# Operand split on ScalarE and VectorE from PSUM, scatters behind the query block copies, loops over four slots

## The chip, the cores and the metric

The kernel runs on one core of one Trainium2 chip. The metric is the device time of one execution in microseconds (us), lower is better. The engines are TensorE (PE in profile rows; PEld is its weight load), VectorE (DVE), ScalarE (ACT), GpSimd (POOL) and SyncE (SP); a "q" behind a name is the engine's own instruction stream that issues DMAs or handles registers.

## What is computed

One layer with cross attention and then a mixture of experts, over 64 sequences of 128 tokens of width 128, each with a context of 120 rows. Cut to what matters:

```
x = x + xattn(layernorm(x), ctx)          # 16 heads of width 8, softmax over 120 keys, Wo and bias
h = layernorm(x)
probs = softmax(h @ Wr.T)                 # 8 experts, the top 2 are kept
x = x + sum over the 2 of prob_e * (gelu(h @ W1[e] + b1[e]) @ W2[e] + b2[e])
```

## The kernel before

Everything stands in one function, `moe_attention`, with one instruction stream per engine written out by hand and semaphores between them. It has two phases.

**Phase one, the slots.** The 64 sequences are 32 chunks of two (`NCH`). A loop body called a slot runs on every engine; `slots` (L236) calls it for s = -2 to 3 written out, for 4 to 27 in a hardware loop of two slots per turn, and for 28 to 33 written out. In slot s the engines work on different chunks at once: attention scores and weighting of chunk s (`by_key`, `weigh`), projections and the row maxima of chunk s+1 (`project`, `by_query`, `best`), the transposes of chunk s+2 to come, the layer norm of chunk s+3, and routing, positions and scatter of chunks s-1 and s-2. A slot on TensorE has eight steps t = 0 to 7.

The parts that the change touches:

- **The transposed operand.** In step t = 1 TensorE transposes the normalised x and the context of chunk s+2 into the PSUM bank `small[1]` (L1202, L1204). ScalarE copies it to SBUF, `xcT` (L1003, in its step t = 2, ahead of the exponentials of t = 3). GpSimd then splits it into a high part `xcTh` (L478) and a rest `xcTl` (L480), both fp32r, which the projections of the next slot read (L1098 to L1100). The values matmul (L1114) reads `xcT` itself.
- **The position matmuls.** Five small matmuls (L1220 to L1223) count how many tokens go to each expert ahead of each token. They write the same bank `small[1]` and so wait until it was copied away. They stand in step t = 2. VectorE reads them at L669 (`position(0)`), between its first and second row maximum.
- **The row maxima.** VectorE reduces eight score tiles per slot (`best(u)`, L606), which TensorE makes in `by_query(c, u)` (L1138) into three PSUM banks in turn: by_query(3) and those after it wait until best(u-3) has freed the bank. Between the maxima VectorE runs a chain of tiny operations for the reciprocal square root (`newton`, L616 to L626).
- **The scatter.** The normalised rows of a chunk lie in `rows`, positions in `posi` (two buffers each). GpSimd doubles the rows (L494 to L497, chunk s-1) and at the end of slot s issues four indirect DMAs (L504, 128 rows each) for chunk s-2, once VectorE has made the positions (L685).
- **The queue of SP.** It issues in each slot the loads of x and ctx, the block copies `kb<-ks` and `qb<-qs` (L347, four DMAs each) and, after a wait for the query block copies, two DMAs that put the negated maxima into `qb` (L353).
- In eight slots (0, 1 and 28 to 33, `WSLOTS`) GpSimd also splits the weights of one expert (L486, L488), and SP loads and saves them.

**Phase two, the tiles.** 39 tiles of 512 rows go through their expert (`tiles`, L246, a loop of two tiles per turn), results are scattered, and a last pass adds them up.

In the rows of the GpSimd part, the splitting of the operand and the scatter read:

```
g.tensor_scalar(xcTh[k][:, :], xcT[k][:, :], 1.0, 0.0, ALU.mult, ALU.add).then_inc(hi_done, 1)
alone(pool, hi_done, c.count(1, 1))
g.tensor_tensor(xcTl[k][:, :], xcT[k][:, :], xcTh[k][:, :], ALU.subtract).then_inc(hl_done, 1)
```

## Time and profile before

| | us |
| --- | --- |
| median of the 3 runs | 1067.65 |
| lowest and highest of them | 1066.93 and 1073.15 |
| the profiled execution, its own time | 1071.43 |
| its span, first to last instruction | 1069.7 |

The mean granted TensorE clock of the profiled execution was 0.926 of full speed. All rows below are from this execution; their times are us from the start of the span. Between a span and an execution's own time lie 1.73 us outside of the profile's instructions.

How to read the views: a timeline row is start, length, engine, line, operation, output<-input, shapes and count, and in square brackets the idle time before it with what ended it. A group row has after the bar the busy time, the mean ns of one, and the idle time before with its releaser. The chain of waits is followed backwards from the last instruction, so what stands in it set the end.

### The profile page before, as it was taken

To read this page: it belongs to the slowest core of one execution; us is meant where nothing else is said; L and a number is where in the kernel's file an instruction comes from. 1 tells how busy PE (TensorE), PEld (TensorE's weight loads), DVE (VectorE), ACT (ScalarE), POOL (GpSimd) and SP (SyncE) were. 2 spreads that over 40 slices of the span, in tenths; PEclk is the share of its full clock that TensorE was granted. 3 is DMA by queue.
4 is the path that set the end of the run, shared out by engine and by line. 5 is a ranking of instruction groups with operands and counts; after the bars stand their busy time and mean duration, and the time that the engine had idled before them with its cause. 6 is when DMAs were issued, how large, how long until landed. Compare 5 with 4: busy or idle time off the path is not lost.

```text
span 1069.7 us, 23998 instructions
## 1 busy us (share of the span) xinstructions
PE 828.8 (77%) x5926; PEld 582.5 (54%) x5926; DVE 778.5 (73%) x2536; ACT 540.1 (50%) x1001; POOL 488.1 (46%) x705
## 2 busy tenths in 40 slices
PE   0587989898989989898988888059888888888700
PEld 0455565665656666565656554037666666666500
DVE  8865888888898888889888876626565666565535
ACT  1144555454555555455555543047667676777500
POOL 6222334353433434343433544605667666767620
PEclk9888999999999999999999986569999999999955
DMA  1234324232333324233333444456566666656359
GB/s 46 53 105 128 94 74 105 60 102 74 98 79 79 98 64 106 67 98 79 88 89 83 140 129 132 157 183 210 186 193 218 196 210 195 213 179 204 110 163 308
DMA packets 154718, 138.82 MB, mean 130 GB/s; under 512 B 25742, under 2 KB 122363, under 8 KB 153660
## 3 DMA queue, kind: packets, MB, share of 16 engines
q1 hardware_dynamic: 137148, 117.15, 38.7%
q0 software_dynamic: 9088, 17.07, 4.6%
q10 hardware_dynamic: 8448, 4.20, 1.3%
q8 instruction: 14, 0.23, 0.1%
q14 instruction: 20, 0.16, 0.0%
HBM read 72.61 MB, written 33.92 MB: 100 GB/s over the span
## 4 chain that ended last, share of the span: by engine, by line
PE 34%; DVE 22%; issue 16%; DMA 11%; SPq 6%; POOL 6%; ACT 3%; DVEq 1%; POOLq 1%; ACTq 0%
DVE mx L606 6%; POOL yd L536 5%; PE bank L1148 4%; DMA b2tile<-bsb 4%; PE bank L1158 4%; PE bank L1138 3%; DVE vyy L623 3%; PE bank L1098 3%; PE bank L1121 2%; PE bank L1100 2%; PE bank L1099 2%; DMA wsp<-yd 2%; DMA kb<-ks 2%; PE bank L1262 1%; DVE rows L709 1%
## 5 line engine op out<-in xcount | busy, mean ns | idle before, releaser
L536 POOL DMA_INDIRECT yd<-vs,idn x156 | 164.5, 1054 | 107.0 <-DVE vs L914 69.6
L504 POOL DMA_INDIRECT xd<-rows,posi x128 | 126.5, 989 | 159.0 <-DVE posi L685 123.4
L969 ACT ACTIVATE pt<-bank 120x512 f32<-120x512 f32 x256 | 145.6, 596 | 104.0 <-PE bank L1148 103.3
L894 DVE TENSOR_TENSOR qb<-hid,qb 128x512 fp32r<-128x512 f32 x156 | 108.5, 695 | 115.5 <-ACT hid L1054 115.2
L606 DVE TENSOR_REDUCE mx<-bank 128x4 f32<-128x480 f32 x256 | 161.3, 652 | 12.5 <-PE bank L1138 12.4
L1051 ACT ACTIVATE qb<-bank,b1tile 128x512 fp32r<-128x512 f32 x156 | 107.7, 690 | 79.4 <-PE bank L1313 73.3
L1138 PE MATMUL bank<-kb,qs 128*128 128x480 f32 x256 | 103.7, 451 | 47.1 <-DVE mx L606 34.8
L1148 PE MATMUL bank<-qb,ks 128*120 128x512 f32 x256 | 122.4, 498 | 5.7 <-DMA qb<-negm 5.5
L1158 PE MATMUL bank<-pt,vs 120*32 120x128 f32 x2048 | 113.2, 294 | 3.5 <-ACT pt L969 1.4
L1054 ACT ACTIVATE hid<-bank,b1tile 128x512 f32<-128x512 f32 x156 | 106.5, 683 | 0.0
L1296 PE MATMUL bank<-qb,kb 128*128 128x512 f32 x156 | 71.5, 458 | 33.3 <-DMA b2tile<-bsb 29.1
L1138 PEld LDWEIGHTS bank<-kb,qs 128*128 128x128 f32 x256 | 48.4, 199 | 88.7 <-DVE mx L606 67.4
L494 POOL TENSOR_SCALAR rows<-rows 128x256 f32<-128x256 f32 x32 | 13.2, 412 | 141.9 <-DVE rows L709 141.9
L962 ACT ACTIVATE part<-bank,rowselq 128x512 fp32r<-128x512 f32 x64 | 44.1, 688 | 60.9 <-PE bank L1104 60.9
L1148 PEld LDWEIGHTS bank<-qb,ks 128*120 128x120 f32 x256 | 45.1, 186 | 51.7 <-issue 32.5
L1158 PEld LDWEIGHTS bank<-pt,vs 120*32 120x32 f32 x2048 | 41.3, 110 | 51.5 <-issue 21.7
L601 DVE TENSOR_TENSOR qs<-bank,part 128x512 fp32r<-128x512 f32 x64 | 44.2, 691 | 33.5 <-ACT part L962 31.4
L962 ACT ACTIVATE part<-bank,rowselk 128x480 fp32r<-128x480 f32 x64 | 42.4, 662 | 46.8 <-PE bank L1102 45.8
L1311 PE MATMUL bank<-kb 128*128 128x512 f32 x156 | 62.9, 403 | 1.5 <-DVE kb L898 1.4
L1313 PE MATMUL bank<-kb 128*128 128x512 f32 x156 | 62.2, 398 | 0.0
L1299 PE MATMUL bank<-qb,kb 128*128 128x512 f32 x156 | 61.9, 397 | 0.0
L1297 PE MATMUL bank<-qb,kb 128*128 128x512 f32 x156 | 61.6, 395 | 0.0
(192 smaller groups left out, 2044.9 us busy)
## 6 DMA issues: line engine op xcount, KB each, us to landing
kb<-wd SPq DMA_DIRECT2D x78, 512.0 KB, 5.0
qb<-qs SPq DMA_DIRECT2D x128, 128.0 KB, 2.4
kb<-ks SPq DMA_DIRECT2D x128, 120.0 KB
rows<-xd SPq DMA_DIRECT2D x39, 264.0 KB, 2.7
wd<-wsp SPq DMA_DIRECT2D x8, 1024.0 KB, 4.9
xres<-in_x SPq DMA_DIRECT2D x32, 128.0 KB, 2.1
hid<-in_L_ffn_W SPq DMA_DIRECT2D x16, 256.0 KB, 5.3
pt<-yd SPq DMA_DIRECT2D x16, 256.0 KB, 5.6
```

The lines of the kernel that those rows point to most:

```text
L504: g.indirect_dma_start(xd, bass.IndirectOffsetOnAxis(ap=posi[r.parity][:, bk:bk + 1], axis=0), rows[r.parity][:, bk // 2, bk % 2, :], None ...
L536: g.indirect_dma_start(yd, bass.IndirectOffsetOnAxis(ap=idn[k][:, j:j + 1], axis=0), yrow[k][:, j, :], None, bounds_check=2 * NTOK - 1, oo ...
L606: v.tensor_reduce(mx[:, b, gg, :], wide[(4 + u) % 3][:, 0:J * KL].rearrange("p (j k) -> p j k", j=J), op=ALU.max, axis=AX.X).then_inc(w_fr ...
L894: v.tensor_tensor(hhl[:, 1, c, :], hid[:, c % 2, :], hhl[:, 0, c, :], ALU.subtract).then_inc(h_lo, 1)
L962: a.activation(dst, src, ACT.Identity, scale=rowsel[1 - u // 2][:, 0:1]).then_inc(w_part, 1)
L969: a.activation(pt[t % NP][:].rearrange("p j q -> p (j q)"), scores[t % 2][0:KL, :], ACT.Exp, scale=SCALE).then_inc(exp_done, 1)
L1051: a.activation(hhl[:, 0, c, :], bank[c][:, :], ACT.Gelu, bias=bias).then_inc(h_hi, 1)
L1054: a.activation(hid[:, c % 2, :], bank[c][:, :], ACT.Gelu, bias=bias).then_inc(h_val, 1)
L1138: t_.matmul(wide[(4 + u) % 3][:, 0:J * KL].rearrange("p (j k) -> p j k", j=J), qs[c.parity][:, b, g, :], kb[c.parity][:, g, :, b * KL:(b + ...
L1148: t_.matmul(scores[t % 2][0:KL, :].rearrange("p (j q) -> p j q", j=J), ks[s.parity][:, g, b * KL:(b + 1) * KL], qb[s.parity][:, b, g, :, : ...
L1158: last = t_.matmul(heads[R * j:R * j + R, g * S:(g + 1) * S], vs[s.parity][:, b, G * g + j, :], pt[t % NP][:, j, :], start=True, stop=True ...
L1296: t_.matmul(y[:, :], w[:, 0, 1, cs], hhl[:, 0, c, :], start=c == 0, stop=False)
```

## The change

- The split of the transposed operand leaves GpSimd. ScalarE writes `xcTh` (fp32r) straight from PSUM (128x496) and then copies the context part alone (128x240) into a new tile `ctxT` for the values matmul. VectorE makes `xcTl` from PSUM minus `xcTh` with one tensor_tensor (128x496), which stands between newton(2) and best(0); its end, not ScalarE's, now says that the bank is free (`tx_taken`).
- The position matmuls move from step t = 2 to step t = 3 of TensorE, behind by_query(2) and by_query(3).
- The scatter of a chunk is issued one slot later (chunk s-3), ahead of the doubling of rows, and behind a wait until the query block copies of chunk s+1 have landed (`qblk`). `rows`, `posi` and the scatter's semaphores become four each, and VectorE waits for the scatter of four chunks before instead of two. The last two scatters are issued at the ends of slots 32 and 33.
- The wait for `qblk` ahead of the maxima DMAs moves from SP's queue to VectorE, between its two operations on `negm`.
- The loops over slots and over tiles take four per turn. The written-out slots and tiles stay the same ones (slots -2 to 3 and 28 to 33, tiles up to 3 and from 36).

```diff
@@ -29,20 +29,24 @@
-    def __init__(self, pair, parity):
-        self.pair, self.parity = pair, parity
+    def __init__(self, quad, phase):
+        self.quad, self.phase, self.parity = quad, phase, phase % 2
     def __add__(self, k):
-        n = self.parity + k
-        return At(self.pair + n // 2 if n // 2 else self.pair, n % 2)
+        n = self.phase + k
+        return At(self.quad + n // 4 if n // 4 else self.quad, n % 4)
...
-        return self.pair * (2 * each) + (self.parity * each + more)
+        return self.quad * (4 * each) + (self.phase * each + more)
...
-        return self.pair * each + (each + more)
+        return self.quad * (2 * each) + (self.phase // 2 * each + each + more)
+
+    def turns(self, each, more=0):
+
+        return self.quad * each + (each + more)
@@ -73,14 +77,15 @@
         two = lambda name: [sem(f"{name}{k}") for k in range(2)]
+        four = lambda name: [sem(f"{name}{k}") for k in range(4)]
...
         xn = [sb(f"xn{k}", [P, 2, D]) for k in range(2)]
-        rows = [sb(f"rows{k}", [P, 2, 2, ROW]) for k in range(2)]
-        xcT = [sb(f"xcT{k}", [P, N2 + KW]) for k in range(2)]
+        rows = [sb(f"rows{k}", [P, 2, 2, ROW]) for k in range(4)]
+        ctxT = [sb(f"ctxT{k}", [P, K2]) for k in range(2)]
@@ -236,22 +241,22 @@
             for s in range(-2, 4):
-                body(At(s // 2, s % 2), s)
-            with eng.Fori(2, NCH // 2 - 2) as pair:
-                body(At(pair, 0), None)
-                body(At(pair, 1), None)
+                body(At(s // 4, s % 4), s)
+            with eng.Fori(1, NCH // 4 - 1) as quad:
+                for phase in range(4):
+                    body(At(quad, phase), None)
             for s in range(NCH - 4, NCH + 2):
-                body(At(s // 2, s % 2), s)
+                body(At(s // 4, s % 4), s)
...
             for t in range(-1, 4):
-                body(At(t // 2, t % 2), t)
-            with eng.Fori(2, NT // 2 - 1) as pair:
-                body(At(pair, 0), None)
-                body(At(pair, 1), None)
-            for t in range(2 * (NT // 2 - 1), NT + 1):
-                body(At(t // 2, t % 2), t)
+                body(At(t // 4, t % 4), t)
+            with eng.Fori(1, NT // 4) as quad:
+                for phase in range(4):
+                    body(At(quad, phase), None)
+            for t in range(4 * (NT // 4), NT + 1):
+                body(At(t // 4, t % 4), t)
@@ -347,7 +352,6 @@
                     sp.wait_ge(nm_split, c.count(2, 2))
-                    sp.wait_ge(qblk[c.parity], c.uses(64))
@@ -449,14 +453,22 @@
             g.memset(zrows[:, :, D:D + 1].bitcast(I32), NOWHERE).then_inc(zrow_done, 1)
-            for k in range(2):
+            for k in range(4):
...
             g.iota(tix[:], [[1, NT], [0, E]], base=0, channel_multiplier=0, allow_small_or_imprecise_dtypes=True).then_inc(kept, 1)
-            pool.wait_ge(kept, 9)
+            pool.wait_ge(kept, 11)
+
+            def scatter(r):
+
+                alone(pool, pos_done, r.count(1, 1))
+                for bk in range(4):
+                    g.indirect_dma_start(xd, bass.IndirectOffsetOnAxis(ap=posi[r.phase][:, bk:bk + 1], axis=0),
+                                         rows[r.phase][:, bk // 2, bk % 2, :], None,
+                                         bounds_check=SPARE - 1, oob_is_err=False).then_inc(scat[r.phase], 16)
@@ -469,15 +481,6 @@
                     last.then_inc(xbo_done, 1)
-                if exists(n, 2):
-
-                    k = c.parity
-                    pool.wait_ge(tx_taken, c.count(1, 1))
-                    if n is None or n >= 0:
-                        alone(pool, w_full, s.count(12, 4))
-                    g.tensor_scalar(xcTh[k][:, :], xcT[k][:, :], 1.0, 0.0, ALU.mult, ALU.add).then_inc(hi_done, 1)
-                    alone(pool, hi_done, c.count(1, 1))
-                    g.tensor_tensor(xcTl[k][:, :], xcT[k][:, :], xcTh[k][:, :], ALU.subtract).then_inc(hl_done, 1)
@@ -486,24 +489,22 @@
                     g.tensor_tensor(wsp[:, 1], hid[:], wsp[:, 0], ALU.subtract).then_inc(wsplit, 1)
+                if exists(n, -3) and (n is None or n <= NCH):
+                    if exists(n, 1):
+                        alone(pool, qblk[1 - s.parity], (s + 1).uses(64))
+                    scatter(s + -3)
...
                     alone(pool, ln2_done, r.count(1, 1))
-                    rw = rows[r.parity]
+                    rw = rows[r.phase]
...
                     alone(pool, rows2, r.count(3, 3))
-                if exists(n, -2):
-
-                    r = s + -2
-                    alone(pool, pos_done, r.count(1, 1))
-                    for bk in range(4):
-                        g.indirect_dma_start(xd, bass.IndirectOffsetOnAxis(ap=posi[r.parity][:, bk:bk + 1], axis=0),
-                                             rows[r.parity][:, bk // 2, bk % 2, :], None,
-                                             bounds_check=SPARE - 1, oob_is_err=False).then_inc(scat[r.parity], 16)
+                if n is not None and n >= NCH:
+                    scatter(s + -2)
@@ -680,9 +681,9 @@
                         dve.wait_ge(pos_chain, r.count(3, 3))
-                        if exists(n, -4):
-                            dve.wait_ge(scat[r.parity], r.uses(64, -64))
-                        v.tensor_copy(posi[r.parity][:, :], posf[:, :]).then_inc(pos_done, 1)
+                        if exists(n, -6):
+                            dve.wait_ge(scat[r.phase], r.turns(64, -64))
+                        v.tensor_copy(posi[r.phase][:, :], posf[:, :]).then_inc(pos_done, 1)
@@ -703,10 +704,10 @@
                             dve.wait_ge(x2t_full, s.count(1, -1))
-                        if exists(n, -3):
-                            dve.wait_ge(scat[m.parity], m.uses(64, -64))
+                        if exists(n, -5):
+                            dve.wait_ge(scat[m.phase], m.turns(64, -64))
                         for b in range(2):
-                            last = v.tensor_scalar(rows[m.parity][:, b:b + 1, 0, 0:D], xres[:, bass.ds(m.count(2, b), 1), :],
+                            last = v.tensor_scalar(rows[m.phase][:, b:b + 1, 0, 0:D], xres[:, bass.ds(m.count(2, b), 1), :],
@@ -760,6 +761,11 @@
                     dve.wait_ge(nm_full, c.count(1))
+                if exists(n, 2):
+
+                    f = s + 2
+                    dve.wait_ge(hi_done, f.count(2, 2))
+                    v.tensor_tensor(xcTl[f.parity][:, 0:N2 + K2], small[1][:, 0:N2 + K2], xcTh[f.parity][:, 0:N2 + K2], ALU.subtract).then_inc(tx_taken, 1)
@@ -780,6 +786,7 @@
                     v.tensor_scalar(negm[k][:, 0, :], nsrc, -1.0, None, ALU.mult).then_inc(nm_split, 1)
+                    dve.wait_ge(qblk[k], c.uses(64))
@@ -804,10 +811,11 @@
             for k in range(2):
-                put(v.memset(xcT[k][:, N2 + K2:N2 + KW], 0.0))
+                put(v.memset(xcTh[k][:, N2 + K2:N2 + KW].bitcast(F32), 0.0))
+                put(v.memset(xcTl[k][:, N2 + K2:N2 + KW].bitcast(F32), 0.0))
...
             dve.wait_ge(ident_done, 2)
-            slot(At(-2, 1), -3)
+            slot(At(-1, 1), -3)
@@ -998,9 +1006,10 @@
                         if n is None or n >= 0:
-                            act.wait_ge(hl_done, s.count(1, 1))
+                            act.wait_ge(w_full, s.count(12, 4))
                             act.wait_ge(v_full, s.count(1, 1))
-                        a.activation(xcT[f.parity][:, 0:N2 + K2], small[1][:, 0:N2 + K2], ACT.Copy).then_inc(tx_taken, 1)
+                        a.activation(xcTh[f.parity][:, 0:N2 + K2], small[1][:, 0:N2 + K2], ACT.Copy).then_inc(hi_done, 1)
+                        a.activation(ctxT[f.parity][:, :], small[1][:, N2:N2 + K2], ACT.Copy).then_inc(hi_done, 1)
@@ -1089,7 +1098,7 @@
                 if u == 0:
-                    pe.wait_ge(hl_done, c.count(1, 1))
+                    pe.wait_ge(tx_taken, c.count(1, 1))
@@ -1112,7 +1121,7 @@
                     last = t_.matmul(small[0][0:KL, b * D:(b + 1) * D],
-                                     xcT[c.parity][:, N2 + b * KL:N2 + (b + 1) * KL], wraw[:, 2, :], start=True, stop=True)
+                                     ctxT[c.parity][:, b * KL:(b + 1) * KL], wraw[:, 2, :], start=True, stop=True)
@@ -1206,7 +1215,7 @@
                         by_query(c, 2 * t - 3, n)
-                    if exists(n, -2) and t == 2:
+                    if exists(n, -2) and t == 3:
@@ -1239,7 +1248,7 @@
                         for b in range(2):
-                            last = t_.transpose(small[0][:, b * S:(b + 1) * S], rows[1 - s.parity][:, b, 0, 0:D], ident[:, :])
+                            last = t_.transpose(small[0][:, b * S:(b + 1) * S], rows[(s + -1).phase][:, b, 0, 0:D], ident[:, :])
```

How the order of the instructions moves at three places in the loop over slots. First TensorE around steps 2 and 3 (bank1, bank2 and bank0 are the `wide` banks of by_query, bank7 is `small[1]`, bank3 and bank4 the scores, bank5 the heads). Before:

```order
L1138 MATMUL bank1<-kb0,qs0 128x480 [waits w_free]
L1138 MATMUL bank2<-kb0,qs0 128x480 [waits w_free]
L1212 REGISTER_ALU
L1220 MATMUL bank7<-taken,tri 128x8 [waits top_chain,tx_taken]
...
L1223 MATMUL bank7<-taken,ones 128x8
L1154 REGISTER_ALU
L1158 MATMUL bank5<-pt3,vs1 32x128 [waits exp_done]
L1158 MATMUL bank5<-pt3,vs1 32x128 x3
L1148 MATMUL bank4<-qb1,ks1 120x512 [waits exp_done]
L1138 MATMUL bank0<-kb0,qs0 128x480 [waits w_free]
L1137 REGISTER_ALU
L1138 MATMUL bank1<-kb0,qs0 128x480 [waits w_free]
```

The same place in the changed kernel:

```order
L1147 MATMUL bank1<-kb1,qs1 128x480 [waits w_free]
L1147 MATMUL bank2<-kb1,qs1 128x480 [waits w_free]
L1163 REGISTER_ALU
L1167 MATMUL bank5<-pt3,vs0 32x128 [waits exp_done]
L1167 MATMUL bank5<-pt3,vs0 32x128 x3
L1157 MATMUL bank4<-qb0,ks0 120x512 [waits exp_done]
L1147 MATMUL bank0<-kb1,qs1 128x480 [waits w_free]
L1146 REGISTER_ALU
L1147 MATMUL bank1<-kb1,qs1 128x480 [waits w_free]
...
L1229 MATMUL bank7<-taken,tri 128x8 [waits top_chain]
...
L1232 MATMUL bank7<-taken,ones 128x8
```

The five position matmuls now stand behind the fourth matmul of by_query, the second one into bank1.

Then VectorE at its first two row maxima (mx; place is position(0), yy and vyy belong to newton). Before:

```order
L621 TENSOR_TENSOR yy<-y0 128x4 [waits ln_chain]
L762 REGISTER_ALU
L605 ISA [waits nm_full]
L606 TENSOR_REDUCE mx<-bank1 128x4 [waits w_full]
L614 REGISTER_ALU
L623 TENSOR_TENSOR vyy<-yy,nve 128x4 [waits ln_chain]
L669 TENSOR_TENSOR place<-bank7,region 128x16 [waits pos_full]
L671 TENSOR_TENSOR before<-before,taken2 128x8
L614 REGISTER_ALU
L626 SCALAR_TENSOR_TENSOR y1<-vyy,y0 128x4 [waits ln_chain]
L605 REGISTER_ALU
L606 TENSOR_REDUCE mx<-bank2 128x4 [waits w_full]
```

The same place in the changed kernel:

```order
L622 TENSOR_TENSOR yy<-y0 128x4 [waits ln_chain]
...
L768 TENSOR_TENSOR xcTl0<-bank7,xcTh0 128x496 [waits hi_done,nm_full]
L606 ISA
L607 TENSOR_REDUCE mx<-bank1 128x4 [waits w_full]
L615 REGISTER_ALU
L624 TENSOR_TENSOR vyy<-yy,nve 128x4 [waits ln_chain]
L670 TENSOR_TENSOR place<-bank7,region 128x16 [waits pos_full]
L672 TENSOR_TENSOR before<-before,taken2 128x8
...
L627 SCALAR_TENSOR_TENSOR y1<-vyy,y0 128x4 [waits ln_chain]
L606 REGISTER_ALU
L607 TENSOR_REDUCE mx<-bank2 128x4 [waits w_full]
```

The subtraction stands ahead of the first maximum, and the operation that waits for the position matmuls stays ahead of the second.

Last GpSimd in one slot of the loop. Before:

```order
L470 TENSOR_TENSOR xres<-xres,bob 128x128
L262 ISA [waits tx_taken]
L478 TENSOR_SCALAR xcTh0<-xcT0 128x512 [waits w_full,ident_done]
L480 TENSOR_TENSOR xcTl0<-xcT0,xcTh0 128x512 [waits hi_done,ident_done]
L262 ISA
L494 TENSOR_SCALAR rows1<-rows1 128x2x128 [waits ln2_done,ident_done]
L495 TENSOR_SCALAR rows1<-idf 128x4
L262 ISA
L497 TENSOR_SCALAR idf<-idf 128x4 [waits rows2,ident_done]
...
L504 DMA xd<-rows0,posi0 70144x132 [waits pos_done,ident_done]
L504 DMA xd<-rows0,posi0 70144x132 x3
```

The same in the changed kernel:

```order
L482 TENSOR_TENSOR xres<-xres,bob 128x128
L267 ISA
L267 ISA [waits qblk1,ident_done]
L469 DMA xd<-rows1,posi1 70144x132 [waits pos_done,ident_done]
L469 DMA xd<-rows1,posi1 70144x132 x3
L267 REGISTER_ALU
L501 TENSOR_SCALAR rows3<-rows3 128x2x128 [waits ln2_done,ident_done]
L502 TENSOR_SCALAR rows3<-idf 128x4
L267 ISA
L504 TENSOR_SCALAR idf<-idf 128x4 [waits rows2,ident_done]
```

The two splitting operations are gone, and the scatter stands in the middle of the slot, ahead of the rows.

## Rows read from the trace of the kernel before

**Rows 1.** Stages of a slot: span, busy PE, PEld, DVE, ACT, POOL; clock; DMA.

```profile
406.90:415.40 8.50, 6.85 (x65) 3.58 (x65) 8.19 (x26) 4.09 (x9) 2.51 (x5) 1.00 0.25 62
```

**Rows 2.** The chain of waits from 400 to 440 us, shares by line.

```profile
by line: issue 14.2%; PE bank L1148 10.8%; DVE mx L606 8.0%; PE bank L1158 6.8%; PE bank L1098 6.2%; DVE vyy L623 5.7%; PE bank L1100 5.0%; PE bank L1099 5.0%; PE bank L1138 4.8%; PE bank L1121 4.4%; PE bank L1262 2.9%; PE bank L1104 2.6%; 
```

**Rows 3.** Timeline of one slot around the first two row maxima.

```profile
405.89 0.59 ACT L1003 ACTIVATE xcT<-bank 128x496 f32<-128x496 f32 x1
...
406.33 2.58 SPq L347 DMA_DIRECT2D qb<-qs  x4
...
406.36 0.70 PE L1138 MATMUL bank<-kb,qs 128*128 128x480 f32 x2
406.37 1.08 ACT L969 ACTIVATE pt<-bank 120x512 f32<-120x512 f32 x2
...
407.01 0.66 DVE L606 TENSOR_REDUCE mx<-bank 128x4 f32<-128x480 f32 x1 [0.15 <-PE bank L1138]
407.02 0.17 PE L1223 MATMUL bank<-taken,ones 128*128 128x8 bf16 x1
...
407.12 0.42 PE L1158 MATMUL bank<-pt,vs 120*32 120x128 f32 x8
...
407.50 1.28 POOL L480 TENSOR_TENSOR xcTl<-xcT,xcTh 128x512 fp32r<-128x512 f32 x1 [0.16 <-POOL xcTh L478]
...
407.58 1.23 DVE L623 TENSOR_TENSOR vyy<-yy,nve 128x4 f32<-128x4 f32 x1
...
407.80 0.59 PE L1138 MATMUL bank<-kb,qs 128*128 128x480 f32 x2
...
408.73 0.16 DVE L669 TENSOR_TENSOR place<-bank,region 128x16 f32<-128x16 f32 x1
...
408.95 0.64 DVE L606 TENSOR_REDUCE mx<-bank 128x4 f32<-128x480 f32 x1
...
409.65 0.48 PE L1138 MATMUL bank<-kb,qs 128*128 128x480 f32 x1 [0.48 <-DVE mx L606]
```

**Rows 4.** Groups of 150 to 600 us.

```profile
L601 DVE TENSOR_TENSOR ks<-bank,part 128x480 fp32r<-128x480 f32 x48 | 31.4, 655 | 7.0 <-ACT part L962 7.0
...
L494 POOL TENSOR_SCALAR rows<-rows 128x256 f32<-128x256 f32 x24 | 9.9, 413 | 109.9 <-DVE rows L709 109.9
...
L994 ACT ACTIVATE vs<-bank 120x256 f32<-120x256 f32 x24 | 9.0, 376 | 0.0
```

**Rows 5.** Timeline of the end of that slot and the start of the next.

```profile
416.91 0.59 DVE L695 TENSOR_SCALAR xn<-xres,mv,y 128x128 f32 x2
...
417.82 0.29 DVE L570 TENSOR_TENSOR on<-bank,rden 128x128 f32<-128x128 f32 x1
...
418.27 0.29 PE L1126 MATMUL bank<-ident,on 128*128 128x128 f32 x1
418.45 1.03 POOL L504 DMA_INDIRECT xd<-rows,posi  x1 [4.14 <-DVE posi L685]
...
418.79 0.73 PE L1148 MATMUL bank<-qb,ks 128*120 128x512 f32 x2 [0.23 <-DMA qb<-negm]
```

**Rows 6.** Timeline, a slot in which the bias addition on GpSimd met VectorE.

```profile
100.90 0.88 POOL L470 TENSOR_TENSOR xres<-xres,bob 128x128 f32<-128x128 f32 x2 [3.11 <-DVE xn L695]
...
101.44 0.29 DVE L570 TENSOR_TENSOR on<-bank,rden 128x128 f32<-128x128 f32 x1
```

**Rows 7.** The chain of waits of 576 to 700 us, slot 30.

```profile
632.06 4.87 DMA kb<-ks
```

**Rows 8.** Timeline of slot -2.

```profile
36.05 0.55 PE L1098 MATMUL bank<-xcTh,wkhi 128*128 128x256 f32 x1 [8.10 <-DMA augx<-maskd]
...
36.40 0.16 DVE L621 TENSOR_TENSOR yy<-y 128x4 f32<-128x4 f32 x1
```

**Rows 9.** DMA queues and issues of 180 to 600 us.

```profile
q8 instruction: 1, 0.02, 0.0%
...
qb<-qs SPq DMA_DIRECT2D x92, 128.0 KB, 2.4
```

More of the change, by code:

```diff
@@ L148, in moe_attention @@
         posf = sb("posf", [P, 4])
-        posi = [sb(f"posi{k}", [P, 4], I32) for k in range(2)]
+        posi = [sb(f"posi{k}", [P, 4], I32) for k in range(4)]
         idf = sb("idf", [P, 4])
@@ L208, in moe_attention @@
         lnx_done, ln2_done, ln_chain, dve_chain = sem("lnx_done"), sem("ln2_done"), sem("ln_chain"), sem("dve_chain")
-        tx_full, tx_taken, hi_done, hl_done, xbo_done = (sem(k) for k in ("tx_full", "tx_taken", "hi_done", "hl_done", "xbo_done"))
+        tx_full, tx_taken, hi_done, xbo_done = (sem(k) for k in ("tx_full", "tx_taken", "hi_done", "xbo_done"))
         w_full, w_part, w_free = sem("w_full"), sem("w_part"), sem("w_free")
@@ L220, in moe_attention @@
             sem(k) for k in ("pos_full", "pos_taken", "pos_chain", "pos_done", "hot_done", "kept"))
-        scat, rows2, ids_done = two("scat"), sem("rows2"), sem("ids_done")
+        scat, rows2, ids_done = four("scat"), sem("rows2"), sem("ids_done")
         zrow_done, spare_done, b_in = sem("zrow_done"), sem("spare_done"), sem("b_in")
@@ L365, in _ @@
                 sp.dma_start(xd[bass.ds(row, TB), :].rearrange("(p n) w -> p n w", p=P), zrows[:, :, :]).then_inc(tail_done, 16)
-            for k in range(2):
-                sp.wait_ge(scat[k], 64 * (NCH // 2))
+            for k in range(4):
+                sp.wait_ge(scat[k], 64 * (NCH // 4))
             sp.wait_ge(wsave, 16 * E)
@@ L451, in _ @@
             g.memset(zrows[:, :, D:D + 1].bitcast(I32), NOWHERE).then_inc(zrow_done, 1)
-            for k in range(2):
+            for k in range(4):
                 g.memset(rows[k][:, :, :, D:ROW], 0.0).then_inc(kept, 1)
@@ L652, in route @@
                         dve.wait_ge(top_chain, r.count(6, 4))
-                        v.tensor_tensor(rows[r.parity][:, :, :, D + 1], tope[:, :, 0:2],
+                        v.tensor_tensor(rows[r.phase][:, :, :, D + 1], tope[:, :, 0:2],
                                         tinv[:].rearrange("p (b a) -> p b a", a=1).to_broadcast([P, 2, 2]),
@@ L862, in _ @@
             v.tensor_copy(wrT[:, :], small[0][:, 0:E]).then_inc(prep, 1)
-            dve.wait_ge(kept, 9)
+            dve.wait_ge(kept, 11)
             put(v.tensor_copy(tri[:, :], trif[:, :]))
@@ L1025, in take_on @@
                 act.wait_ge(ont_full, s.count(2, k + 1))
-                if isinstance(s.pair, int) and s.count(2, k) == 0:
+                if isinstance(s.quad, int) and s.count(2, k) == 0:
                     pass
```

## The prediction

> **What bounds the kernel now.** I read the busy shares by slice first (VectorE and TensorE are both nearly full in phase one, VectorE is less so in phase two), then the stages of one slot, the chain of waits, and the timeline of a slot. The chain shows that no engine bounds alone. In a slot's first part TensorE runs without a gap; from the first row maximum on, VectorE and TensorE hand each other the three banks. In that part VectorE is busy 8.19 of 8.50 us [rows 1]. In the chain of 400 to 440 us the tiny operation vyy (L623) has 5.7% [rows 2]. It works on 128x4 numbers, and such an operation takes 0.16 us [rows 8]; in the slot shown it took 1.23, from 407.58 to 408.81, just as long as GpSimd's subtraction for `xcTl` (407.50 to 408.78) [rows 3]. The Trainium skill (SBUF — State Buffer, Who interferes with whom) says that VectorE with two SBUF inputs and GpSimd exclude each other for a whole instruction; the trace agrees in that slot. So the change removes about 1.07 us of standstill from the path of each slot. Phase two is touched only by the loop's length.
>
> **The change part by part, for one slot of the loop.**
>
> *GpSimd's two splitting operations go.* vyy falls back to 0.16 us: -1.07. What is late next is the new operation ahead of the first maximum and the position matmuls.
>
> *ScalarE's second copy.* The high part starts when the old copy did, 405.89, and takes about as long, 0.59. The context part is like the copy of 120x256, 0.376 us [rows 4]; two exponentials in a row take 1.08, so about 0.1 of an operation overlaps with the next, and the second copy runs from 406.38 to 406.76. The exponentials of steps 3 and 4 start 0.29 later, at 406.66 instead of 406.37 [rows 3]. weigh(3) needs the first of them (end 407.26) and starts at 407.36 instead of 407.12.
>
> *VectorE's subtraction.* It is 128x496 from PSUM and SBUF, like the 128x480 of L601: 0.655 us, with 0.1 overlapped [rows 4]. It can start at about 406.95, so the first maximum, 407.01 before, starts at 407.55 and ends at 408.21. It has one SBUF input, and L601 is the row it is nearest to; bounds 0.6 and 0.7.
>
> *The position matmuls move behind by_query(3).* by_query(3) needs the first maximum and all of TensorE's work before it. A release from a maximum took 0.06 (the maximum of 408.95 ended at 409.59, TensorE started at 409.65), so 408.27 by VectorE. By TensorE: from weigh(3) to by_query(2) it is 0.68 (407.12 to 407.80) and to the next 0.29 (half of 0.59), so 407.36 + 0.97 = 408.33, which ends last. In step 2 the last position matmul ended at 407.19, 0.54 after the second by_query matmul started (406.36 + 0.29) [rows 3]. So the positions are ready at 408.87, and place (L669) runs at 408.92. Before it ran at 408.73, straight behind the stalled vyy. VectorE takes its instructions in order, so the second maximum, everything behind it, and by_query(4) with it move by the same 0.2 us. The standstill of 1.07 is thus paid back by 0.54 for the subtraction and about 0.7 of waiting for TensorE. Bounds: -0.1 if TensorE is there early, +0.4 if the exponential's delay counts whole. That is +0.19 here; I take +0.22, since a slot with a shorter standstill gains less. There are 26 slots with all of this (2 to 27): 26 x 0.22 = **+5.7**.
>
> *The scatter moves to the middle of the slot.* The query copies are issued from 406.33 for 2.58 us [rows 3] and land 2.4 later [rows 9], at 411.3. After a wait GpSimd takes 0.9 to its first scatter: posi stands right behind xn, which ended at 417.50, and L504 started at 418.45 [rows 5]. Four scatters, 1.03 and a gap each, about 1.3, end at 417.4. The doubling of rows (0.413 for the long one [rows 4]) then falls on VectorE's xn (416.91 to 417.50 before [rows 5]), which had GpSimd quiet beside it. If it stalls xn by up to 0.4, the operation `on` (ended 418.11) is late for TensorE, which took it at 418.27, so about 0.1 is free. Bounds 0 and 0.3; I take half: 26 x 0.15 = **+3.9**. The bias addition of GpSimd moves to the start of the slot; at 100.90 it lay beside `on`, which took its usual 0.29 [rows 6], so 0. The scatters' transfers leave the key block copies, which TensorE does not wait for in this stretch, and come to the maxima DMAs, for which it already waits 0.23 at by_key(0) [rows 5]: bounds 0 and +0.3 per slot, I take 0 and keep the other end.
>
> *VectorE's wait for the query copies* stands before the second operation on negm, at about 415.6. Behind it on VectorE stand that operation, the routing maxima and xn; SP's maxima DMAs and by_key(0) wait for it. The copies landed at 411.3, so over 4 us hide it: 0. Were that gone, each us late would be a us per slot.
>
> *Written-out slots.* In slot -2 the high and low part were ready long before TensorE needed them: it waited for the mask row until 36.05 [rows 8]. Now VectorE makes the low part behind its yy of 36.40, third of the slot: 36.65 + 0.65 = 37.3, **+1.2**. In slot 30 TensorE waited 4.87 us for key copies [rows 7] (the query copies usually land in 2.4 [rows 9]), beside weight loads, saves and scatters; the scatters go, and GpSimd's weight splitting, which stalls VectorE, can start some 2 us earlier and hide in such waits. I give both together 2 us in slots 28 and 29, 1 in slots 30 and 0 each: **-4**, bounds -7 and 0.
>
> *The loops of four.* Half of the jumps go; no gap at a jump is in the rows, so 0.
>
> Sum: 5.7 + 3.9 + 1.2 - 4 = +6.8, about **+7 us**. On the profiled execution's own 1071.4 (span 1069.7 and 1.7 around it) that is 1078.4. The median of the runs is 3.8 lower than that execution, so I predict 1067.65 + 7 = about **1075**. By the parts' bounds the likeliest case has 1068 to 1083 for its own.
>
> **The rivals.**
>
> *A: VectorE's loop no longer stays on chip (slower).* From 180 to 600 us one single block of instructions is fetched, on q8 [rows 9]: the loops of two slots run from what is held. The body doubles; VectorE's is the longest of the four engines that are not TensorE, about 250 instructions before and 500 now with the register work. If that is more than is held, each of the 5 jumps back (six turns) waits for a fetch. The nearest row is a small transfer's landing, 2.4 us: 5 x 2.4 = 12, so +19 and 1087. It decides at the first jump back that leaves a gap on VectorE. The Trainium skill (Runtime: NRT & Kernel Launch, Instruction fetch mechanics) states a buffer of 512 instructions in blocks of 256 for engines other than TensorE, and a fetch stall at a taken jump whose target has left it; by that the body of about 500 would hardly fit wherever it starts. No row before shows such a stall, because no body was long enough. Against it: blocks may be fetched ahead of the jump.
>
> *B: the end of the slot fills up (slower).* The full prices of the doubling (0.3) and of the maxima DMAs behind scatter traffic (0.3) instead of 0.15: +0.45 x 26 = 12 more, 1087 too. For it: by_key(0) is on the edge [rows 5]. Against: the scatters move few bytes.
>
> *C: the standstill was all and the wait is hidden (faster).* If place finds its positions ready, each slot gains 1.07 - 0.54 = 0.53: -14, with the other terms 1.2 - 4 that is -17, and with the doubling half hidden 1053. Against it stands the order: by_query(3) needs the first maximum, and place needs what stands behind by_query(3).
>
> *D: the parts cancel (no change).* +5.7 becomes 0 if TensorE's part is 0.2 shorter: 1069. It lies in the likeliest case's range.
>
> **How the numbers follow.** A measurement of this kernel can tell about 1%, 10.7 us, from no change. The likeliest case with D 0.44 (a sixth of it over +10.7), A 0.28 (nearly all slower), B 0.12 (slower), C 0.16 (faster). Slower by over 1%: 0.07 + 0.27 + 0.12 = 0.46; faster 0.16; within 1%: 0.38. The range leaves out the best of C and the worst of A with B: 1056 to 1092.
>
> **What would show it.** In the profile after: vyy at 0.16 us throughout; VectorE idle 0.3 to 0.5 us before place, released by the last position matmul; the first maximum about 0.5 later against by_query(0); ScalarE's exponential of step 3 later by 0.3; slots longer by 0.2 to 0.4 us. A shows as fetches all through phase one and a gap on VectorE once in four slots. B shows as xn longer than 0.35 and a larger wait for qb<-negm. I am wrong if place follows vyy without a gap, or if the slots are shorter.

## The result and the profile after

| | us |
| --- | --- |
| kernel before, median of 8 runs | 1068.55 (1066.79 to 1073.15) |
| kernel after, median of 8 runs | 1085.81 (1084.33 to 1088.04) |
| ratio, 95% interval | 1.0156 [1.0137, 1.0176] |
| profiled execution after: span, mean clock | 1089.2, 0.917 |

The change makes the kernel slower by 1.6%, 17 us. The prediction said 1075, slower by 7: the side is right and the measured time is within the range, but the size is not, and the largest cost is one that the sum had put at 0.

The page of the kernel after, busy time by engine and DMA queues (packets, MB, share of 16 engines):

```profile
PE 840.6 (77%) x5926; PEld 589.5 (54%) x5926; DVE 754.4 (69%) x2570; ACT 548.4 (50%) x1033; POOL 425.9 (39%) x643
...
q14 instruction: 55, 0.45, 0.1%
q8 instruction: 17, 0.28, 0.1%
```

Instruction fetches have grown. From 180 to 600 us before there was one [rows 9]; the same view of the kernel after:

```profile
q14 instruction: 32, 0.26, 0.2%
q8 instruction: 2, 0.03, 0.0%
```

The chain of waits of the kernel after, 180 to 607 us, has exactly five pieces of "issue" (time in which the engine waited for nothing that the profile shows) longer than 1.5 us; the chain of before has none there:

```profile
211.93 2.43 issue
...
291.60 2.51 issue
...
370.34 2.43 issue
...
448.92 2.38 issue
...
527.56 2.42 issue
```

They are four slots apart, and each stands at VectorE's jump back. In the trace's packets an instruction fetch on q14 begins 1.0 to 1.1 us behind each of the five jumps (449.53 for the jump of 448.4), and VectorE goes on 1.8 to 1.9 us later. The chain around the fourth (start, length, what):

```profile
448.51 0.33 DVE xn L696
448.84 0.08 DVE posi L686
448.92 2.38 issue
451.30 0.05 DVEq L245
```

VectorE has done the last instruction of its turn (posi), then nothing for 2.4 us, then goes on in the sequencer with the loop's line, L245. The timeline there shows who waits:

```profile
448.76 0.16 DVE L686 CAST posi<-posf 128x4 int32<-128x4 f32 x1
...
451.65 0.26 DVE L567 RECIPROCAL rden<-bank 128x16 f32<-128x16 f32 x1 [2.73 <-issue]
451.94 0.29 DVE L571 TENSOR_TENSOR on<-bank,rden 128x128 f32<-128x128 f32 x1
...
452.38 0.30 PE L1135 MATMUL bank<-ident,on 128*128 128x128 f32 x1 [2.37 <-DVE on L571]
```

TensorE needs `on` at just this place and stands for 2.37 us. The standstill also costs clock. Stages of this slot (the last three columns are granted clock, DMA share, GB/s):

```profile
440.00:449.00 9.00, 7.54 (x66) 4.78 (x66) 8.31 (x36) 3.05 (x8) 4.75 (x7) 1.00 0.23 67
449.00:452.00 3.00, 1.01 (x9) 0.80 (x7) 0.32 (x2) 1.00 (x2) 0.87 (x2) 1.00 0.29 82
452.00:454.20 2.20, 1.60 (x14) 0.89 (x14) 2.07 (x11) 1.29 (x3) 0.00 (x0) 0.99 0.06 20
454.20:457.20 3.00, 3.00 (x22) 2.29 (x18) 1.42 (x11) 0.55 (x2) 0.00 (x0) 0.50 0.68 149
457.20:460.00 2.80, 2.80 (x30) 2.41 (x26) 1.20 (x3) 1.79 (x5) 0.00 (x0) 0.93 0.09 19
```

After the gap, in which TensorE was busy for 1.01 of 3.00 us, it runs 3 us at 0.50 of full clock (the 1.2 GHz level), busy throughout; the 0.93 of the last stage adds another 0.4, so it is 3.4 us in all. 3.4 us at half clock lose about 1.7. So a jump costs 2.4 and about 1.7 more. That agrees with the slots: measured from one `negm` (L788) to the next, an ordinary one lasts 18.6 us and one behind a jump 22.7, so 4.1 us. Every one of the five jumps is followed by such a stretch, of 6.8 us behind the first and of 3.4 behind the others, and in experiment 1 all five have one of 3.4; the kernel before has the granted clock 1.00 all the way from 180 to 600 us.

What else the prediction spoke of, in the groups of 300 to 520 us of the kernel after (12 slots):

```profile
L696 DVE TENSOR_SCALAR xn<-xres,mv,y 128x128 f32 x22 | 6.5, 338 | 0.0
L624 DVE TENSOR_TENSOR vyy<-yy,nve 128x4 f32<-128x4 f32 x35 | 5.5, 156 | 0.4
L670 DVE TENSOR_TENSOR place<-bank,region 128x16 f32<-128x16 f32 x12 | 2.1, 175 | 7.6 <-PE bank L1232 7.6
```

vyy is at 156 ns and its standstill is gone. `place` now idles 7.6 us in 12 slots, 0.63 each, released by the last position matmul. Both were predicted, the idle time as 0.3 to 0.5. xn is not stalled by the row doubling (338 ns; 342 in the same stretch of before).

### The profile page after: what moved, and what is told of

It is laid out like the page before. It is cut to its first block, busy times and chain, and to the rows that moved or that the text cites. A ratio compares the mean times of both kernels' runs of the same rounds, so it can differ in the third digit from the quotient of the medians.

```text
span 1089.2 us, 23543 instructions
## 1 busy us (share of the span) xinstructions
PE 840.6 (77%) x5926; PEld 589.5 (54%) x5926; DVE 754.4 (69%) x2570; ACT 548.4 (50%) x1033; POOL 425.9 (39%) x643
## 4 chain that ended last, share of the span: by engine, by line
PE 31%; DVE 19%; issue 17%; DMA 12%; SPq 7%; ACT 5%; POOL 5%; DVEq 1%; POOLq 1%; ACTq 0%
DVE mx L607 6%; DMA b2tile<-bsb 5%; PE bank L1157 5%; POOL yd L537 4%; PE bank L1167 4%; PE bank L1147 4%; DMA kb<-ks 2%; ACT pt L977 2%; DMA qb<-negm 2%; DMA wsp<-yd 2%; PE bank L1107 2%; PE bank L1130 2%; PE bank L1109 2%; PE bank L1108 2%; SPq L352 1%
## 5 line engine op out<-in xcount | busy, mean ns | idle before, releaser
L1147 PE MATMUL bank<-kb,qs 128*128 128x480 f32 x256 | 107.6, 462 | 38.7 <-DVE mx L607 25.7
L1157 PE MATMUL bank<-qb,ks 128*120 128x512 f32 x256 | 125.4, 510 | 8.6 <-DMA qb<-negm 8.3
L1320 PE MATMUL bank<-kb 128*128 128x512 f32 x156 | 62.4, 400 | 1.6 <-DMA b1tile<-bsb 1.6
L1322 PE MATMUL bank<-kb 128*128 128x512 f32 x156 | 62.4, 400 | 0.0
L1321 PE MATMUL bank<-kb 128*128 128x512 f32 x156 | 61.5, 394 | 0.0
```

The source lines that it names most:

```text
L1147: t_.matmul(wide[(4 + u) % 3][:, 0:J * KL].rearrange("p (j k) -> p j k", j=J), qs[c.parity][:, b, g, :], kb[c.parity][:, g, :, b * KL:(b + ...
L1157: t_.matmul(scores[t % 2][0:KL, :].rearrange("p (j q) -> p j q", j=J), ks[s.parity][:, g, b * KL:(b + 1) * KL], qb[s.parity][:, b, g, :, : ...
```

## Experiments

In the trace one can count the instructions between two jumps back, register work included. VectorE has 257 per turn before and 512 after; ScalarE has 108 and 216.

### 1. Only VectorE's loop is doubled

```
-            slots(dve, slot)
+            slots_four(dve, slot)   # Fori(1, NCH // 4 - 1), four slots per turn
```

> The kernel before, with nothing changed but VectorE's loop over slots, which takes four slots per turn (body about 506 instructions instead of 253). Theory A (a long body is fetched again at each jump back; in the trace of the kernel after, five jumps leave a gap of 2.4 to 2.5 us on VectorE in the chain, and the slots with a jump are about 4.1 us longer than the others): the time rises by 5 to 6 x 4.1 = 20 to 24 us to about 1090, by at least 5 x 2.4 = 12 us (1080) if no clock loss follows, and the fetches appear on the instruction rows of the DMA queues. Rival (the gaps come from another part of the change, such as GpSimd's, ScalarE's or TensorE's longer loops): within 3 us of the kernel before.

Measured: 1.0189 [1.0165, 1.0212] of the kernel before, 20 us. The kernel before with nothing but this edit is as slow as the kernel after. Its chain has the same five pieces, 78 us apart:

```profile
212.59 2.59 issue
...
291.06 2.40 issue
...
369.28 2.38 issue
...
447.57 2.45 issue
...
525.92 2.47 issue
```

Its DMA queues from 180 to 600 us show the same fetches:

```profile
q14 instruction: 32, 0.26, 0.2%
```

Its body has 499 instructions. Set against the trace of before, each slot with a jump adds 3.9 to 4.1 us, and the `negm` of slot 27 comes 19.2 later. The clock falls here too, after a stage in which TensorE was busy for 0.65 of 3.00 us (stages of this kernel, columns as above):

```profile
448.00:451.00 3.00, 0.65 (x6) 0.44 (x4) 0.58 (x4) 0.66 (x1) 1.99 (x2) 1.00 0.36 110
...
453.20:456.20 3.00, 3.00 (x18) 2.29 (x18) 2.17 (x11) 1.02 (x2) 0.99 (x3) 0.51 0.72 184
```

### 2. The kernel after without a jump on VectorE

```
-            slots(dve, slot)
+            slots_flat(dve, slot)   # for s in range(-2, NCH + 2), no Fori
```

> The kernel after, with VectorE's slots all written out and no loop, so that no jump back is left on VectorE; nothing else changes. Theory A: five gaps of 2.4 us and what follows them go, 1086 - 20 to 24 = 1062 to 1066, a little faster than the kernel before. Forecast's own terms without A (the operand split, the row doubling and the start cost 7 us): 1075 even without the gaps. Rival (jumps of the other engines stop the kernel): 1080 or more.

Measured: 0.998 [0.9961, 0.9999] of before. Against the kernel after's 1.0156 the jumps on VectorE are worth 1.8%, 19 us, and the whole rest of the change is 0 to -4 us instead of my +7. The time, 1068.9, lies between the two that were expected (1062 to 1066, and 1075). The granted clock is 1.00 from 180 to 600 us, as before the change. No piece of issue over 1.5 us is left in the chain. The code is still fetched, 19 packets from 180 to 600 us (DMA queues of this kernel):

```profile
q14 instruction: 16, 0.13, 0.1%
q8 instruction: 3, 0.05, 0.1%
```

But straight code is fetched ahead of its use. The jump costs time, not the length of the program. The loops of four of the other engines leave no gap in the chain; TensorE's is among them, with 729 records per turn (weight loads counted, the matmuls behind them not).

### 3. The operand split alone

```
# before, with ctxT, xcTh by ScalarE from PSUM, xcTl by VectorE as in the diff, and
-                    if exists(n, -2) and t == 2:
+                    if exists(n, -2) and t == 3:
```

> The kernel before with one part of the change alone: the operand split moves to ScalarE and VectorE and the position matmuls to step 3; the scatter, the wait for the query copies and the loops of two stay. The forecast priced this part at +0.22 us in each of 26 slots, +5.7, and +1.2 at the start: 1075. By the slots without a jump in the trace after (18.6 us, as long as before) it is 0 in the loop, with VectorE's standstill in the written-out slots gone: 1063 to 1068.

Measured: 1.001 [0.9994, 1.0027], so +1 us; neither the forecast's +7 nor the 1063 to 1068 came. From slot 8 to slot 27 the mean slot is 18.74 us against 18.61 before: +0.12 (predicted +0.22), 3 us over the loop. The standstill of 1.07 was paid back, and here are the two items (12 slots, 300 to 520 us):

```profile
L758 DVE TENSOR_TENSOR xcTl<-bank,xcTh 128x496 fp32r<-128x496 f32 x12 | 8.1, 675 | 0.0
...
L660 DVE TENSOR_TENSOR place<-bank,region 128x16 f32<-128x16 f32 x12 | 2.1, 175 | 7.5 <-PE bank L1221 7.5
```

In return the slots up to slot 8 are 3.5 us shorter together. In slot 0 of the kernel before, GpSimd splits the weights after the operand, and a tiny operation of VectorE stands beside it for 1.95 us (timeline of before):

```profile
65.46 2.35 POOL L488 TENSOR_TENSOR wsp<-hid,wsp 128x1024 fp32r<-128x1024 f32 x1
...
65.88 1.95 DVE L621 TENSOR_TENSOR yy<-y 128x4 f32<-128x4 f32 x1
```

Without the operand on its queue it is done before the row maxima begin (timeline of experiment 3):

```profile
59.33 2.39 POOL L479 TENSOR_TENSOR wsp<-hid,wsp 128x1024 fp32r<-128x1024 f32 x1
```

### 4. The loop over tiles back to two

> The kernel after with the loop over tiles back to two per turn. In the trace after, the end of phase one is about 21.6 us late and the span 19.5 us longer, so phase two gave back some 2 us. If half of the jumps in the tile loops brought that, this kernel takes 1088; if the tile loops' length is nothing, 1086; if long tile bodies cost fetches too, 1080 to 1084.

Measured: 1.0162 [1.0143, 1.0181] of before; the kernel after had 1.0156. The tile loop's length is nothing that this tells from 0.

### 5 and 6. The position matmuls between by_query(2) and by_query(3)

```
                         by_query(c, 2 * t - 4, n)
-                        by_query(c, 2 * t - 3, n)
+                        if t != 3:
+                            by_query(c, 2 * t - 3, n)
                     if exists(n, -2) and t == 3:
...
+                    if exists(n, 1) and t == 3:
+                        by_query(c, 3, n)
```

> The kernel of e3 (before, with the operand split alone) with the position matmuls one place earlier: between by_query(2) and by_query(3), which waits for the first row maximum. In the loop e3's slots last 18.85 and 18.64 us against 18.77 and 18.48 before, and VectorE idles some 0.6 us ahead of place. If that wait for TensorE behind by_query(3) is what pays the standstill back, as the forecast had it, each of about 26 slots gets 0.3 to 0.5 us shorter: 1060 to 1065. If VectorE's wait there is slack that the row maxima make good anyway, the time stays within 2 us of e3's, 1071 to 1075.

> The kernel of e2 (after, VectorE's slots written out) with the position matmuls between by_query(2) and by_query(3). If the wait ahead of place is on the path: 0.3 to 0.5 us in each of 26 slots less than e2's 1069, so 1056 to 1061, faster than both kernels. If it is slack: 1067 to 1070.

Measured: 0.991 [0.9888, 0.9931] on the split alone, and 0.9864 [0.9834, 0.9894] on experiment 2. Compared with experiments 3 and 2 that is 1.0% and 1.2%, 11 to 12 us, from one line moved on TensorE. The mean slot fell from 18.74 to 18.42, and the idle time ahead of place from 7.5 to 3.7 us in 12 slots, 0.32 less in each, which is the whole gain of the slot:

```profile
L660 DVE TENSOR_TENSOR place<-bank,region 128x16 f32<-128x16 f32 x12 | 2.1, 175 | 3.7 <-PE bank L1222 3.7
```

So place's wait was on the path. The 26 slots account for 8 of the 11 to 12 us.

### 7 and 8. How long a body stays, on ScalarE

The kernel before with ScalarE's loop alone at six and at eight slots per turn, 316 and 420 instructions between jumps, and one run of each.

> The kernel before with ScalarE's loop over slots, and no other, at six slots per turn: about 322 instructions per turn instead of 108 (VectorE's 257 are held in the kernel before; 499 in e1 are not). If what is held is near 500 instructions for each such engine, there are no fetches and no gap at the three jumps back: the time of before, 1068 to 1072. If a body must fit in about 256, each of three jumps leaves a gap on ScalarE of about 2.4 us, in part hidden, since ScalarE has idle time in each slot: up to +12.

> The same with ScalarE's loop of eight slots per turn, about 428 instructions. If near 500 are held for any body: no fetches, 1068 to 1072. If code is held in pieces, so that a body that begins in the middle of one needs three of them: fetches and two gaps of about 2.4 us at the jumps back, up to +8.

Measured: 1084.3 and 1075.9 us, one run each, with a median of 1073.2 for before in that series. In both the second case of the expectation holds. Each jump leaves a gap, three in the first kernel and two in the second (2.73 to 2.88 us in the chain). The chain of the first at its second jump:

```profile
363.13 2.73 issue
```

ScalarE's timeline at the same place:

```profile
363.01 0.22 ACT L1026 ACTIVATE tope<-topd 128x16 f32<-128x16 f32 x1 [1.62 <-DVE topd L808]
365.97 1.21 ACT L972 ACTIVATE part<-bank,rowselk 128x480 fp32r<-128x480 f32 x2 [2.74 <-issue]
```

So 316 instructions are not held either. These two traces also part the gap from the clock. An ordinary slot of theirs lasts 18.6 us. The slot with the first jump lasts 22.0 in both, those with a later one 20.5 (six slots per turn, twice) and 20.6 (eight). TensorE stands still for nearly the same time at the first and the second jump of the first kernel, 1.83 and 1.76 us for `onT`. The difference is the clock (stages of this kernel 6 us behind its first and its second jump, columns as above):

```profile
254.40:257.80 3.40, 3.40 (x21) 2.70 (x20) 1.96 (x11) 1.18 (x2) 1.18 (x3) 0.50 0.63 165
369.10:372.50 3.40, 3.40 (x39) 2.72 (x37) 2.28 (x12) 2.20 (x5) 1.20 (x3) 1.00 0.64 165
```

The kernel with eight slots repeats it: 0.50 behind its first jump, 1.00 behind its second. So the half clock is worth 1.4 to 1.5 us of a slot and the gap the other 2. The end of phase one comes 4 to 8 us later than before in all; for what single runs show beyond that (12.9 us more span with six slots, 4.4 with eight) I claim nothing.

### 9 and 10. The position matmuls ahead of by_query(2)

```
-                    if exists(n, 1) and 2 <= t < 6:
+                    if exists(n, 1) and 2 <= t < 6 and t != 3:
...
+                    if exists(n, 1) and t == 3:
+                        by_query(c, 2, n)
+                        by_query(c, 3, n)
```

> The kernel of e5 with the position matmuls one more place earlier, ahead of by_query(2). In e5 VectorE still idles 0.31 us per slot ahead of place (0.62 in e3); the matmuls could start when xcTl is made, about 0.3 earlier. If that rest is on the path too: 26 x 0.31 = 8 us less than e5, 1055 to 1057. If by_query(2), now 0.5 later, delays the row maxima instead: 1063 or more.

> The kernel of e6 with the position matmuls ahead of by_query(2). By the same account 8 us less than e6: 1051 to 1053, the fastest of all. If by_query(2) is late instead: 1059 or more.

Measured: 0.987 [0.984, 0.9899] and 0.9839 [0.981, 0.9868]; the medians are 1056.1 and 1052.9 beside 1072.3 for before. Both beat the kernel before, by 14 and 17 us by the ratios (16 and 19 by these medians), and the kernel after by about 3%. The mean slot is 18.19 us, another 0.22 less, and place waits for nothing but its issue:

```profile
L660 DVE TENSOR_TENSOR place<-bank,region 128x16 f32<-128x16 f32 x12 | 2.1, 175 | 1.1
```

Of the 8 us expected, the loop gave 4.2 from slot 8 to slot 27; by the ratios the step was 0.4% and 0.25%, less than their intervals. The rest of the 0.31 went elsewhere, which I did not follow.

### 11. Experiment 5 with VectorE's slots written out

> The kernel of e5 with VectorE's slots written out; it differs from e6 by the scatter's place, the wait for the query copies and the loops of four of the other engines. If writing out costs nothing and the scatter's move is worth what e6 gains on e5: e5's 1063. If the fetches of straight code cost VectorE 0.1 us per slot (the slots of e2 and e6 scatter by 0.1 to 0.6): 1065 to 1067, and the scatter's move is worth 6 to 8. If writing out itself is the gain, by fewer register instructions: e6's 1059.

Measured: 0.9928 [0.9902, 0.9955], as experiment 5 (0.991), with a mean slot of 18.43 against 18.42. Writing out costs and gives nothing where no jump stalls. What is left between this kernel and experiment 6 (0.9864) is the moved scatter, the moved wait and the other engines' loops of four: a gain of 0.6%, give or take 0.4.

### 12. The other parts of the change without the split

```
# experiment 2, with xcT, GpSimd's two splitting operations and the position matmuls of step 2 as before
```

> The kernel of e2 with the operand split undone (GpSimd splits again, the position matmuls are back in step 2): the change's other parts alone, without the jump's stall. The forecast priced the row doubling at +3.9 and the written-out slots at -4, so about 0: 1068 to 1072 beside the kernel before. If the moved scatter is what gave e2 its lead over e3: 1064 to 1067. If it stalls VectorE with the doubling: above 1074.

Measured: 0.9991 [0.9969, 1.0012], no difference. In the groups of 300 to 520 us the doubling, beside xn now, does stall it, but little: 370 ns instead of 342, 0.06 us per slot with two of them; and vyy is stalled as before:

```profile
L638 DVE TENSOR_TENSOR vyy<-yy,nve 128x4 f32<-128x4 f32 x36 | 16.3, 453 | 0.4
L710 DVE TENSOR_SCALAR xn<-xres,mv,y 128x128 f32<-128x128 f32 x24 | 7.9, 370 | 0.0
```

The mean slot is 18.64 (18.61 before). Experiment 6 against 11 said a gain of 0.2 to 1.0%, this one says between a gain of 0.3% and a loss of 0.1%: whether the moved scatter is worth a few us or none stays open.

## Why the prediction was right or wrong

**The failed step** is "*The loops of four.* Half of the jumps go; no gap at a jump is in the rows, so 0". The rows could not show a gap, because in the kernel before VectorE's body was never longer than 257 instructions. Experiments 1 and 2 show from both sides that this step is the whole slowdown: 20 us put into before, 19 taken out of after. In place of 0, each of the five jumps that are left cost about 4 us (the first, with the longer stretch at half clock, 4.9). The other engines' loops are not part of it.

**Rival A** had the mechanism and the place right: five jumps back, fetches all through phase one, a gap on VectorE once in four slots. It had a chance of 0.28 and should have been the forecast, since the body doubled to twice what any row had shown to be held. Its price was too low: 2.4 us per jump is what the gap itself measures (2.38 to 2.51 in the chain), but the slot loses 3.9 to 4.1. The remainder is the half clock for 3.4 us that TensorE got after its standstill. Experiments 7 and 8 show its size on ScalarE's jumps, where a slot without it is 1.4 to 1.5 us shorter; on VectorE's jumps it was always there. That A's 1087 lies so near to the measured 1086 is luck. It had 8 us too little for the jumps and 7 to 11 too much for the rest of the sum, and its 2.4 came from the landing of 128 KB transfers, which only happens to be as long as this gap.

The Trainium skill (Runtime: NRT & Kernel Launch, Instruction fetch mechanics) says that a taken branch whose target has left the buffer forces a fetch before execution goes on, and the traces agree with a stall at the jump and none in straight code. The buffer of 512 instructions that the Trainium skill gives there is no safe limit for a body here: 499 stalled (experiment 1), and on ScalarE 420 and 316 did (experiments 7 and 8). Its blocks of 256 instructions are not what the traces show for VectorE either. The packets on q14 have 8 KB, and within a turn of the kernel after they follow each other by about 19 us (477.3, 496.1, 515.3), one per slot of 128 instructions. Why the limit lies between 257 and 316 stays open; I did not vary where a body begins.

**The operand split (+5.7 and +1.2)**: the mechanism holds in each item (vyy at 156 ns, 675 ns for the subtraction, a wait of 0.62 ahead of place, released by the last position matmul). The size was +0.12 per slot, not +0.22. That VectorE takes its instructions in order, so that this wait is paid, is shown by experiments 5 and 6. The +1.2 did not come: the first `negm` stands at 52.4 us before and after and at 52.5 in experiment 3. There the first slots went the other way, some -3.5 up to slot 8, since GpSimd's weight splitting no longer stalls the tiny operations between the row maxima.

**The written-out slots (-4)**: I looked for the gain in slots 28 to 30, by earlier transfers. There it did not come: the chain of the kernel after still waits for the key copies, 4.70 us where before has 4.87 [rows 7], and 5.44 for a third one, where the chain of before has no such wait over 2.5:

```profile
610.46 3.72 DMA kb<-ks
...
630.05 4.70 DMA kb<-ks
...
652.78 5.44 DMA kb<-ks
```

A gain came in slot 0, by the other half of the sentence (weight splitting earlier) and from the split: 17.6 us from one `negm` to the next instead of 22.3, and experiment 3 has it too. But the kernel after gives it back in the slots behind. At the last `negm` ahead of its first jump it leads the kernel before by only 0.7 us, and experiment 2 is 0.5 behind there. From the `negm` of slot 30 to the end of the span the kernel after takes 419.7 us and before 423.0. Over all traces it is 416.4 to 420.6 with the moved scatter (six kernels) and 418.2 to 427.9 without (eight). That hints at some 3 us of gain there, but the ranges overlap, so it is not shown.

**The row doubling (+3.9)**: 0 in the kernel after, but only just. Its doubling ends 0.05 to 0.13 us ahead of xn, here 0.12 (timeline of the kernel after):

```profile
447.68 0.45 POOL L501 TENSOR_SCALAR rows<-rows 128x256 f32<-128x256 f32 x1
...
448.25 0.59 DVE L696 TENSOR_SCALAR xn<-xres,mv,y 128x128 f32 x2
```

In experiment 6 both start together, and xn is stalled (its group of 300 to 520 us, and one slot):

```profile
L701 DVE TENSOR_SCALAR xn<-xres,mv,y 128x128 f32<-128x128 f32 x24 | 9.0, 415 | 0.0
```

```profile
377.74 0.44 POOL L506 TENSOR_SCALAR rows<-rows 128x256 f32<-128x256 f32 x1
377.74 0.78 DVE L701 TENSOR_SCALAR xn<-xres,mv,y 128x128 f32<-128x128 f32 x2
```

That is 415 ns against 340 in experiment 5, 0.15 us per slot with its two, which is the price that the forecast took. Experiment 10 has 390 ns, experiment 12 370. So the price was right, and what failed was where the doubling would stand.

**The wait for the query copies (0)** and **rival B**: no wait of VectorE for them is in the chain of the loop; xn is at 338 ns. B fell. **Rival C** (faster) fell because place waits; with that wait gone, in experiment 9, the slot gains 0.42 us of the 0.53 that C gave it. **Rival D** (the parts cancel) is what the change without its jumps does: 0.998.

## What to carry to other kernels

Before unrolling a hardware loop, count the instructions of its body on each engine, register work included, and compare with the longest body that the trace shows running without fetches. Beyond that each jump back costs a fetch plus what the waiting engines lose by it; fewer jumps then cost more than many short ones, and straight code costs nothing. When a stall is moved off an engine, look at what stands next in its order: here 0.6 us per slot of waiting for five tiny matmuls ate the gain, and placing them two matmuls earlier brought 1 to 1.5%.

## What the runs showed of the hardware

- A jump back in a loop of 499 or 512 instructions on VectorE stalls it 2.4 to 2.6 us in the chain (experiment 1, the kernel after); with 257 it does not (before). On ScalarE 316 and 420 stall 2.7 to 2.9 us (experiments 7 and 8), 216 do not (experiment 2). I had not expected the limit so far below 500.
- A standstill of TensorE of about 2.4 us was followed, some 2 us after work went on, by 3.4 us at half clock. So a stall of 2.4 us on VectorE cost the slot 3.9 to 4.1, about 1.6 times its length. It is not certain: of two standstills of 1.8 us (experiment 7) one was followed by it and one was not, and it made 1.5 us of difference.
- VectorE's xn (128x128, one tensor input in SBUF) took 415 ns on the mean beside GpSimd's doubling of rows and 338 without it (experiment 6, the kernel after).
- Straight code on VectorE costs no time that can be measured (experiment 11 beside 5), though it is fetched all the while (19 packets in 420 us in experiment 2).
